# Two-layer model on one core: output projection split and moved, front stage in three steps, expert numbers loaded by fours

**Trace summary.** How to read it: one execution, slowest core, us unless ns; L and a number is a source line. 1 busy time by engine, 2 the same in 40 slices (tenths; PEclk the granted TensorE clock), 3 DMA queues, 4 the chain that set the end, 5 groups by cost and what they waited for, 6 DMA issues and landing times. The chain is left out here.

```text
span 3240.2 us, 55765 instructions
## 1 busy us (share of the span) xinstructions
PE 2767.0 (85%) x16782; PEld 2056.2 (63%) x16782; DVE 2214.5 (68%) x5095; ACT 2002.8 (62%) x4382; POOL 1835.8 (57%) x1452
## 2 busy tenths in 40 slices
PE   3799999978399466387569999999999999999998
PEld 2366666656398244276447777777777777777775
DVE  2466666665465466555458888888778888888876
ACT  3454444523355344455358888888888888888876
POOL 2322222235000434233259989898898989989897
PEclk8799998989699666699779999999999999999999
DMA  5345544457543734456476666665766657666563
GB/s 137 111 161 170 173 162 158 167 170 247 149 126 111 257 103 136 119 185 193 135 222 191 182 192 189 192 192 180 222 182 183 196 171 208 180 201 182 177 193 109
DMA packets 312582, 559.94 MB, mean 173 GB/s; under 512 B 46934, under 2 KB 162038, under 8 KB 311798
## 3 DMA queue, kind: packets, MB, share of 16 engines
q1 hardware_dynamic: 300006, 522.81, 52.8%
q0 software_dynamic: 12288, 33.57, 3.2%
HBM read 439.50 MB, written 120.90 MB: 173 GB/s over the span
## 5 line engine op out<-in xcount | busy, mean ns | idle before, releaser
L2567 POOL TENSOR_TENSOR mm<-mt,cb 128x1024 f32<-128x1024 f32 x192 | 464.0, 2417 | 166.8 <-ACT mt L2526 166.8
L2509 ACT ACTIVATE mt<-a_wide,a_tok 128x128 f32<-128x128 f32 x1536 | 485.6, 388 | 6.6 <-POOL mm L2567 6.6
L2653 DVE SCALAR_TENSOR_TENSOR cv<-bank,taps,cv 128x509 f32<-128x509 f32 (+2 forms) x576 | 429.4, 746 | 13.6
L2444 PE MATMUL bank<-yz,wo 128*128 128x512 f32 x768 | 361.3, 593 | 0.0
L59 PE MATMUL bank<-f,wi 128*128 128x512 f32 x768 | 321.2, 418 | 13.9 <-DMA wi<-ssm_wi_split 13.9
L60 PE MATMUL bank<-f,wi 128*128 128x512 f32 x768 | 304.7, 397 | 0.0
L61 PE MATMUL bank<-f,wi 128*128 128x512 f32 x768 | 304.5, 396 | 0.0
L2588 POOL TENSOR_TENSOR yz<-y,zs 128x512 f32<-128x512 f32 x192 | 245.3, 1278 | 15.1
L2584 POOL TENSOR_TENSOR y<-t 128x512 f32<-128x512 f32 x192 | 245.3, 1278 | 2.3 <-DVE t L2700 2.3
L2598 POOL TENSOR_TENSOR y<-y,ys 128x512 f32<-128x512 f32 x184 | 234.1, 1272 | 1.2 <-ACT ys L2522 0.8
L1766 POOL DMA_INDIRECT fr_ring<-expert_scratch,disp_place x64 | 66.0, 1032 | 287.1 <-POOLq L79 256.8
(11 more groups left out here) (449 smaller groups left out, 7376.6 us busy)
## 6 DMA issues: line engine op xcount, KB each, us to landing
wi<-ssm_wi_split SPq DMA_DIRECT2D x192, 512.0 KB, 4.2
a_wide<-a_scratch SPq DMA_DIRECT2D x192, 512.0 KB
l_fw<-ffn_split SPq DMA_DIRECT2D x72, 768.0 KB, 4.9
ea<-ea_scratch SPq DMA_DIRECT2D x384, 128.0 KB, 3.2
wo<-ssm_wo_scaled SPq DMA_DIRECT2D x192, 128.0 KB, 3.1
ssm_wi_split<-l_s_out SPq DMA_DIRECT2D x24, 512.0 KB
sorted_scratch<-fr_zeros SPq DMA_DIRECT2D x4, 3072.0 KB, 24.3
ey_x<-sorted_scratch SPq DMA_DIRECT2D x96, 128.0 KB
```

Of the source, the lines that this page charges most:

```text
L2444: i = pe.matmul(bank[:, OUT + m, :], wo[:, g % R, m * P:(m + 1) * P], yz[:, g % 2], start=t == 0, stop=t == LAST)
L2509: i = act.activation(mt[:, h, chunk(j)], a_wide[:, g % R, h, chunk(j)], ACT.Relu, bias=a_tok[:, s * NJ + j, 2 * t + h:2 * t + h + 1], scal ...
L2567: pl.tensor_tensor(mm[:], mt[:], cb[:, s * NJ:(s + 1) * NJ, :].rearrange("p j t -> p (j t)") .unsqueeze(1).broadcast_to([P, 2, TS]), ALU.m ...
L2653: dve.scalar_tensor_tensor(cv[:, a:TS], bank[:, X, 0:TS - a], taps[:, t, k:k + 1], cv[:, a:TS], ALU.mult, ALU.add).then_inc(ph["tap"], 1)
```

**Old kernel.**

| | before |
|---|---|
| time, median of 3 | 3,242.65 us |
| time of the profiled execution | 3,241.96 us |
| its span | 3,240.2 us |
| PE busy | 2,767.0 us (85%) |
| DVE busy | 2,214.5 us (68%) |
| ACT busy | 2,002.8 us (62%) |
| POOL busy | 1,835.8 us (57%) |
| mean granted TensorE clock | 0.913 |
| state-space stage, 1,700 to 3,240 us | PE 1,508.1, DVE 1,253.7, ACT 1,234.1, POOL 1,358.6 us busy; clock 1.00 |
| front stage, 1,110 to 1,345 us | PE 147.6, DVE 156.4, ACT 113.3, POOL 95.7 us busy; clock 0.69 |

**Reference program.**

```python
xn = _rms(x, norm_w)
proj = xn @ in_proj_w.T
z, xc, B, C, dt = jnp.split(proj, [D_INNER, 2 * D_INNER, 2 * D_INNER + gn, 2 * D_INNER + 2 * gn], axis=-1)
...
xc = jax.nn.silu(conv_out)
...
def step(h, ins):
    x_t, B_t, C_t, dt_t = ins
    dA = jnp.exp(A * dt_t)[..., None, None]
    h = dA * h + B_t[..., :, None] * x_t[..., None, :]
    y_t = jnp.einsum('bhnp,bhn->bhp', h, C_t) + D_param[None, :, None] * x_t
    return (h, y_t)
...
y = _rms(y, inner_norm_w)
y = y * jax.nn.silu(z)
out = y @ out_proj_w.T
return x + out * RES_MULT
```

**Patch.**

1. State-space stage: the output projection takes split operands (three matmuls for each half in place of one plain float32 matmul), ScalarE copies the high part and VectorE subtracts the low part at the start of each beat, and TensorE does it directly behind the input projection.
2. Layer 0 writes the scaled output weights in split form too.
3. `front` has three steps (a, b one beat behind, c two beats behind) and one more beat; the normalisation's end is in step b.
4. In both expert stages the expert numbers are loaded four at a time, without the run-time bounds check.

```diff
@@ ssm, TensorE
                 def project_out(g):
                     t, s = g % NCT, g // NCT
-                    done(pe, "yz", g)
+                    done(pe, "y_lo", g)
                     landed(pe, "wo", g)
                     if t == 0:
                         done(pe, "evac", s - 1)
                     for m in range(KD):
-                        i = pe.matmul(bank[:, OUT + m, :], wo[:, g % R, m * P:(m + 1) * P], yz[:, g % 2],
-                                      start=t == 0, stop=t == LAST)
+                        a = m * P
+                        i = mm3(pe, bank[:, OUT + m, :], (wo[:, g % R, a:a + P], wo[:, g % R, MP_OUT + a:MP_OUT + a + P]),
+                                (y_hi[:], y_lo[:]), t == 0, t == LAST)
                     i.then_inc(ph["out"], 1)
...
                         project(k, Z, 0, "zp")
+                    if has(k - 4):
+                        project_out(k - 4)
                     if has(k - 1):
                         scores(k - 1)
                         update(k - 1)
...
                         mean_square(e // NCT)
-                    if has(k - 4):
-                        project_out(k - 4)
                     if has(k):
                         turn(k)
@@ ssm, ScalarE
+                def output_high(g):
+                    done(act, "yz", g)
+                    done(act, "out", g - 1)
+                    act.activation(y_hi[:], yz[:, g % 2], ACT.Copy).then_inc(ph["y_hi"], 1)
...
                 for k in BEATS:
+                    if has(k - 4):
+                        output_high(k - 4)
                     if has(k):
                         convolve(k)
@@ ssm, GpSimd
-                    done(pl, "out", g - 2)
+                    done(pl, "y_lo", g - 2)
@@ ssm, VectorE
+                def output_low(g):
+                    done(dve, "y_hi", g)
+                    done(dve, "out", g - 1)
+                    dve.tensor_tensor(y_lo[:], yz[:, g % 2], y_hi[:].bitcast(F32), ALU.subtract).then_inc(ph["y_lo"], 1)
...
                         evacuate(e // NCT)
+                    if has(k - 4):
+                        output_low(k - 4)
                     if has(k):
                         convolve(k)
@@ layer0, ScalarE and GpSimd, a tile of the state-space weights
-                    w = MLP if n < NT else MP_IN
-                    act.activation(s_out[:, 0:w], s_raw[:, 0:w], ACT.Copy).then_inc(ph["high"], 1)
+                    if n >= NT:
+                        done(act, "s_wo", n - NT)
+                    act.activation(s_out[:, 0:MLP], s_raw[:, 0:MLP], ACT.Copy).then_inc(ph["high"], 1)
...
-                    pl.tensor_tensor(s_out[:, w:2 * w], s_raw[:, 0:w], s_out[:, 0:w].bitcast(F32), ALU.subtract).then_inc(ph["low"], 1)
+                    pl.tensor_tensor(s_out[:, MLP:2 * MLP], s_raw[:, 0:MLP], s_out[:, 0:MLP].bitcast(F32), ALU.subtract).then_inc(ph["low"], 1)
@@ experts and experts1, TensorE
-                    if has(k + 1):
-                        _, v = nc.values_load_multi_w_load_instructions(disp1["expert"][0:1, k + 1:k + 2],
-                                                                       engines=(mybir.EngineType.PE,), min_val=0, max_val=NE - 1)
-                        expert[k + 1] = v[0]
+                    if has(k + 1) and (k + 1) % EL == 0:
+                        n = min(EL, N - k - 1)
+                        _, v = nc.values_load_multi_w_load_instructions(disp1["expert"][0:1, k + 1:k + 1 + n],
+                                                                       engines=(mybir.EngineType.PE,), min_val=0, max_val=NE - 1,
+                                                                       skip_runtime_bounds_check_because=IN_TABLE)
+                        expert.update({k + 1 + i: v[i] for i in range(n)})
@@ front, TensorE
-        BEATS = range(G + 2)
+        BEATS = range(G + 3)
...
                 for k in BEATS:
-                    a, c = k, k - 1
+                    a, c = k, k - 2
...
                     if has(a):
                         rows_turned(a)
+                    if has(c):
+                        project(c)
                     if has(c - 1):
                         tokens(c - 1)
-                    if has(c):
-                        project(c)
                     if has(a):
                         mean(a)
                     if has(c):
                         token_rows(c)
+                        turn(c)
+                        scores(c)
                     if has(a):
                         variance(a)
-                    if has(c):
-                        turn(c)
-                        scores(c)
@@ front, VectorE
-                    a, c = k, k - 1
+                    a, b, c = k, k - 1, k - 2
...
+                    if has(b):
+                        done(dve, "rstd", b)
+                        done(dve, "base", b - 2)
+                        done(dve, "xt", b - 2)
+                        dve.tensor_tensor(xn[:, b % 2], xc[:], both(ln[:, 1, :]), ALU.mult).then_inc(ph["xn"], 1)
+                        done(dve, "rr", b)
+                        done(dve, "f_hi", b - 1)
+                        done(dve, "dt_ps", b - 1)
+                        for i in range(KD):
+                            dve.scalar_tensor_tensor(hm[:, i, :], xc[:, i, :], col("norm_m")[:, i:i + 1], ln[:, 0, :],
+                                                     ALU.mult, ALU.mult).then_inc(ph["hm"], 1)
                     if has(a):
                         done(dve, "mean", a)
+                        done(dve, "xn", a - 1)
+                        done(dve, "hm", a - 1, KD)
                         dve.tensor_tensor(xc[:], acc[:, a % RA], both(bank[:, 2, :]), ALU.subtract).then_inc(ph["xc"], 1)
```

More of the change, by code:

```diff
@@ L229 @@
 PLACE_OPS = 30
+IN_TABLE = "places() counts the experts whose rows have ended, from 0 on, and takes the least of that and the last expert"
 def layer0(nc, pool, bank, xT, gla_w, gla_wo, ffn0, m_dram, ffn_dram, wi_dram, wo_dram, acc_dram, moe0, moe1, down_drams, rows_dram,
@@ L395, in keep @@
                     else:
-                        sp.dma_start(wi_dram[n - NT], s_out[:, 0:2 * MP_IN].bitcast(F32)).then_inc(ph["s_kept"], 16)
-                        sp.dma_start(wo_dram[n - NT], s_out[:, 2 * MP_IN:2 * MP_IN + MP_OUT].bitcast(F32)).then_inc(ph["s_kept"], 16)
+                        parts = s_out[:].bitcast(F32).rearrange("p (h c) -> p h c", h=2)
+                        sp.dma_start(wi_dram[n - NT].rearrange("p (h c) -> p h c", h=2), parts[:, :, 0:MP_IN]).then_inc(ph["s_kept"], 16)
+                        sp.dma_start(wo_dram[n - NT].rearrange("p (h c) -> p h c", h=2), parts[:, :, MP_IN:MLP]).then_inc(ph["s_kept"], 16)
                 def clear(a):
@@ L1334, in _ @@
                 def _(pe):
-                    expert = {}
+                    expert, EL = {}, 4
                     def turn(n):
@@ L1381, in _ @@
                             gate_up(k)
-                        if has(k + 1):
-                            _, v = nc.values_load_multi_w_load_instructions(disp["expert"][0:1, k + 1:k + 2],
-                                                                           engines=(mybir.EngineType.PE,), min_val=0, max_val=E0 - 1)
-                            expert[k + 1] = v[0]
+                        if has(k + 1) and (k + 1) % EL == 0:
+                            n = min(EL, NB - k - 1)
+                            _, v = nc.values_load_multi_w_load_instructions(disp["expert"][0:1, k + 1:k + 1 + n],
+                                                                           engines=(mybir.EngineType.PE,), min_val=0, max_val=E0 - 1,
+                                                                           skip_runtime_bounds_check_because=IN_TABLE)
+                            expert.update({k + 1 + i: v[i] for i in range(n)})
                         if has(k - 1):
@@ L1532, in routed @@
         def routed(k):
-            return (k - 1) // NS - 1 if k > 1 and (k - 1) % NS == 0 else None
-        BEATS = range(G + 2)
-        SCATTER = {NS + 2: (0, 5), NS + 3: (5, 10), NS + 4: (10, NG)}
+            return (k - 2) // NS - 1 if k > 2 and (k - 2) % NS == 0 else None
+        BEATS = range(G + 3)
+        SCATTER = {NS + 3: (0, 5), NS + 4: (5, 10), NS + 5: (10, NG)}
         with nc.Block(no_gpsimd_drain=True) as block:
@@ L1554, in _ @@
                 for k in BEATS:
-                    a, c = k, k - 1
+                    a, b, c = k, k - 1, k - 2
                     if has(a + 1):
                         fetch(a + 1)
+                    if has(b):
+                        bb, ts = at(b)
+                        done(sp, "base", b)
+                        sp.dma_start(acc_dram[bb, :, :, ts], acc[:, b % RA]).then_inc(ph[f"kept{b % RA}"], 16)
+                        done(sp, "f_lo", b)
+                        sp.dma_start(f_dram[b, 0], f_hi[:].bitcast(F32)).then_inc(ph["f_kept"], 16)
```

(113 more changed lines are left out.)

26 lines of the change are left out of this document (4 added, 22 removed).

**Forecast.** ScalarE's round of about 7.8 us, not TensorE, was to set the state-space slot. Gains of 32 (state-space), 26 (experts) and 30 us (front) sum to 88 us, giving 3,155 us; range 3,105 to 3,200 us.

**Outcome.** Change in run time: +3.4%.

The changed kernel takes 3,356.6 us (median of eight runs, 3,343.88 to 3,359.97) against 3,244.02 us before (eight runs, 3,239.55 to 3,250.04): ratio 1.034, 95% interval 1.0323 to 1.0356. It is 112.6 us slower. The profiled execution of after has a span of 3,350.4 us.

A forecast was written before the change was run, and what follows sets the result against it.

The forecast's parts named there:

- VectorE's subtraction falls into its idle time before the taps: State-space slot: the subtraction, priced at 0.68 us, would fit into VectorE's idle time and not lengthen the slot.
- The state-space term: State-space stage: ScalarE's round of about 7.8 us replaces the 7.96 us slot; 0.17 us over 192 slots, about 32 us gained.
- The way to a slower kernel that was named: State-space slots: copy and subtraction line up ahead of the taps, 0.57 us each, 110 us, about 3,296 us; slower 0.05.
- The front stage: Front stage: third step removes TensorE's 7.36 us wait; seven beats at some 6 us, less about 12 us draining, 30 us gained.
- The expert numbers: Both expert stages: one register load in four left over 176 blocks; 132 loads at about 0.2 us recovered, 26 us.
- Layer 0: Layer 0: splitting 24 more weight tiles fits into idle engines and costs nothing.

**Why the prediction was wrong.**

The prediction was 3,155 us, faster, with a range of 3,105 to 3,200 us; the kernel became 112.6 us slower, at 3,356.6 us. The state-space stage works in 192 slots, one for each slab of tokens and tile of channels; in each, VectorE now subtracts the high part of the projection's operand from the operand itself, to get the low part.

**Main cause.** VectorE's new subtraction reads both operands from SBUF, and in these traces such an instruction did not run beside a GpSimd instruction that works on SBUF: whichever started first went through, and the other was held to its end. In the state-space slot the subtraction falls into GpSimd's 2.4 us product, so it lasted 1.81 us in place of 0.68 us, and the convolution's taps, tanh, square, differences and exponential behind it, on which GpSimd's next product waits, closed a round of 8.85 us; the slot was 7.96 us before. With one operand of the subtraction read from PSUM, and nothing else changed, it took 0.68 us, the slot 7.73 us and the kernel 3,145.3 us: 211 us less than the changed kernel. (What was read there is another tensor of the same size, so that kernel leaves the true low part out; it shows the price only.) The Trainium skill states this rule on its page "SBUF — State Buffer", section "SBUF: two separate sides": VectorE and GpSimd share one pair of ports, which is locked for a whole instruction, and a VectorE instruction with two SBUF inputs contends for it with a GpSimd instruction that reads SBUF. This case's traces agree: 1.81 us against 0.68 us.

**The step that failed.** "VectorE's subtraction falls into its idle time before the taps": the price was 0.68 us, and the idle time was to hide it. The place was right and the price was not: it lasted 1.81 us, to 0.55 us past the end of GpSimd's product. VectorE's other instructions in this stage read one operand from PSUM (such a multiplication took 0.68 us inside the same GpSimd product), so the rows of this stage could not show the hold. The trace of before shows it elsewhere: in the front stage one and the same VectorE product, with its tensors in SBUF, takes from 744 to 2,831 ns, with GpSimd's sum of 2.78 us beside it.

```profile
L1855 DVE SCALAR_TENSOR_TENSOR fr_hm<-fr_xc,tab,fr_ln x16: 744/1788/2831, 1090.1 to 1308.9; 128x512 f32<-128x512 f32 x16
```

```profile
1178.57 3.49 DVE L1855 SCALAR_TENSOR_TENSOR fr_hm<-fr_xc,tab,fr_ln 128x512 f32<-128x512 f32 x2
```

```profile
1178.73 2.78 POOL L1776 TENSOR_TENSOR fr_acc<-fr_acc,fr_xn 128x1024 f32<-128x1024 f32 x1 [16.59 <-DVE fr_xn L1850]
```

The first product of each pair started ahead of the sum and went through; the second lasted to 0.55 us past the sum's end. TensorE's wait of 7.36 us in that stage, which the forecast priced, ended with this held product, so the row for the price was at hand.

**The state-space term otherwise.** ScalarE's round with the added copy was put at 7.8 us, 32 us gained; its own terms, 7.26 and 0.59 us, make 7.85 us, which is 0.11 us a slot and 21 us. With the hold gone the slot was 7.73 us and the stage 1,533.7 us against 1,577.9 us: 44 us gained. With no subtraction at all the slot was 7.70 us. So this part of the forecast fits, and the hold hid it. TensorE's idle 197.5 us in front of the moved projection is an effect: with the projection back at its old place the wait was 3.6 us, TensorE idled for GpSimd's results instead (139.2 and 67.7 us), and the kernel still took 3,345.3 us.

**The way to a slower kernel that was named** was ScalarE's copy of the high part and the subtraction in a line ahead of the taps, 0.57 us a slot and 3,296 us. The slot did grow ahead of the taps, by 0.89 us, but behind GpSimd's product: VectorE idled 3.4 us in all for the copy.

**The front stage.** 30 us were forecast, 53.5 us came. TensorE's wait of 7.36 us in each beat (the stage's turn on one slab of tokens) did go, and the beat fell by 10.1 us, from 30.4 to 20.3 us, where 6 us were counted. Another wait grew, for the squares, from 1.53 to 3.29 us. In one beat of each trace the waits fell from 8.9 to 3.3 us, 5.6 us, about what was counted; the other 4.5 us are that TensorE's work, the same matmuls, took 17.0 us in place of 21.5 us. The mean granted clock of these beats was 0.67 before and 0.84 after, so more of the beat ran at 2.4 GHz and less at 1.2 GHz. The router's products, for one, took 3.60 us before, at a granted clock of 0.50 and 3.6 us after TensorE had stood idle for 7.36 us; after the change, where that idle time is gone, they took 1.96 us at 1.00. So the term that the forecast left out here is the clock.

**The expert numbers.** 26 us were forecast, 13.5 us came (11.7 us in layer 1's experts, 1.8 us in layer 0's). The step that failed is the count of 176 blocks: TensorE's idle time at the register load of an expert's number was read in one block of layer 1 (0.42 us, of the weight load; the matmul behind it idled 0.28 us) and carried over to layer 0's 80 blocks, where the same turn of the hidden block idled only 1.0 us in all, for VectorE. From the start of the matmul ahead of that turn to the turn's own start it was 0.17 us in layer 0 before and after, and 0.434 us before against 0.336 us after in layer 1's 96 blocks, about 9.4 of the 11.7 us.

**Layer 0**, which now splits the output weights too, was counted as nothing and took 7.5 us more. The four kernels that split these weights there reached the experts at 875.6 to 884.0 us, the two that do not at 870.1 and 870.5 us. Which of layer 0's engines it holds up stays open.

The 58 us won ahead of the state-space stage were real: with that stage and layer 0 left as before, the kernel took 3,178.1 us, 0.9795 of before. With the hold taken away the kernel came to 3,145.3 us, 10 us from the forecast; that is partly luck, as the state-space and front terms were too small by 12 and 23.5 us, and the expert term and layer 0 too good by 12.5 and 7.5 us.

**What to carry to other kernels.**

Before an elementwise instruction is put on VectorE, look where its operands lie and what GpSimd does at that moment: with both in SBUF and GpSimd busy, count the rest of GpSimd's instruction as well, or look whether an operand can come from PSUM. How the true operand would get there, and at what price, was not tried here. Take its price from a row of the same kind of operands, not of the same size. And where an idle time names a releaser, ask what held the releaser: here TensorE's largest new wait could be taken from its place without any gain, as the same idle time came back in front of other instructions.

**What the runs showed of the hardware.**

The hold worked both ways and by whole instructions: GpSimd's token weighting went from 1,052 to 1,503 ns in the median, and back to 1,048 ns when VectorE's new subtraction read one operand from PSUM; at the end of the stage, on an idle GpSimd, the subtraction came first, took 0.68 us, and GpSimd's sum took 1.62 us (1.29 us in the mean). When GpSimd's 2.4 us product ended, the waiting subtraction went ahead of GpSimd's next instruction: it ended 0.53 to 0.56 us after the product in all 187 slots in which it met it, and in each of them GpSimd's next instruction, the weighting, lasted 1.49 us or more.
